# Routed experts on gathered rows, in place of all experts for all tokens

### What does this kernel compute?

```python
scores = sigmoid(einsum('ed,btd->bte', gate_w, x)) + gate_b
weights, indices = top_k(scores, 4)
weights = weights / weights.sum(-1, keepdims=True)
shared_out = silu(x @ w1_shared) * (x @ w3_shared) @ w2_shared
one_hot = jax.nn.one_hot(indices, 16)
router_probs = (weights[..., None] * one_hot).sum(-2)
h1 = einsum('btd,edc->btec', x, w1_routed)
h2 = einsum('btd,edc->btec', x, w3_routed)
h3 = silu(h1 * h2)
experts_out = einsum('btec,ecd->bted', h3, w2_routed)
routed_out = einsum('bted,bte->btd', experts_out, router_probs)
return shared_out + routed_out
```

### What was edited?

The third stage is gone. In the first stage the router also computes, for each token and each of its four experts, a row in a table of cells in HBM (a cell is 128 rows; 16 cells for each of 16 experts and 16 spare ones, cleared in the first stage). Two matmuls with 0/1 matrices count the tokens before each token. GpSimd scatters the normalised rows by indirect DMA, eight for each batch. Between the stages the shared expert is computed for 16 tiles of tokens; then a table says which cell and expert each of 79 tiles has, and the tiles are worked off in ten groups of up to eight: rows are loaded from the cell, transposed, multiplied in plain float32 with the weights of the expert (kept in SBUF, addressed by a register), and stored to the same cell. In the first 16 steps of the attention GpSimd gathers the four rows of each token and VectorE adds them with their probabilities; in the last unit the gate is applied as each batch's attention is complete. The router of the last batch moves from the attention into the shared tiles.

```diff
+            def clear_cells(b):
+                sp.wait_ge(zeros_made, 1)
+                after(sp, cells_cleared, 16 * b)
+                sp.dma_start(rows_dram.rearrange("(e c p q) d -> c p e (q d)", e=NE + 1, c=NB, p=P)[b],
+                             zeros[:].unsqueeze(1).to_broadcast([P, NE + 1, 2 * D])).then_inc(cells_cleared, 16)
...
-            with sp.Fori(0, NB - 1) as b:
+            for b in range(NB - 1):
                 store_norm(b)
+                if b + 3 < NB:
+                    clear_cells(b + 3)
             sp.wait_ge(yT0_ps, NB)
             for b in range(NB - 1):
                 load_norm(b)
+            for e in range(10):
+                load_expert(e)
             store_norm(NB - 1)
             load_norm(NB - 1)
+            for e in range(10, NE):
+                load_expert(e)
+            def load_rows(i, j, cell):
+                after(sp, xg_ps, i - GROUP + 1)
+                sp.dma_start(xg[:, j, :], cells_dram[bass.ds(cell, 1)].rearrange("a p d -> p (a d)"))\
+                  .then_inc(xg_loaded[j], 16)
+            def store_rows(i, j, cell):
+                sp.wait_ge(y2_sb, NS + i + 1)
+                sp.dma_start(cells_dram[bass.ds(cell, 1)].rearrange("a p d -> p (a d)"), y2[:, j, :])\
+                  .then_inc(y2_stored[j], 16)
...
+            sp.wait_ge(tables_made, 1)
+            sp.wait_ge(cells_sent, 16 * TT * TOPK * NB)
+            c = cells(0, GROUP)
+            for j in range(GROUP):
+                load_rows(j, j, c[j])
+            with sp.Fori(1, NG1 - 1) as g:
+                c = cells(GROUP * (g - 1), 2 * GROUP)
+                for j in range(GROUP):
+                    load_rows(GROUP * g + j, j, c[GROUP + j])
+                    store_rows(GROUP * (g - 1) + j, j, c[j])
...
# TensorE
+            def positions(b, bank, totals=False):
+                pe.wait_ge(route, 19 * b + 8)
+                m, before_tile = (v[:].rearrange("p t e -> p (t e)") for v in (r_m, r_cum))
+                pe.matmul(bank[:, 0:TT * NE], strict_b[:], m, start=True, stop=False)
+                last = pe.matmul(bank[:, 0:TT * NE], ones_b[:], before_tile, start=False, stop=True)
...
+            def shared_up(m):
+                after(pe, u2_sb, m - 1)
...
+                for k in range(KD):
+                    pe.matmul(o, xT1h[:, k, c], w[0][:, k, :], start=k == 0, stop=False)
+                    pe.matmul(o, xT1h[:, k, c], w[1][:, k, :], start=False, stop=False)
+                    last = pe.matmul(o, xT1l[:, k, c], w[0][:, k, :], start=False, stop=k == KD - 1)
+                last.then_inc(up2_ps, 1)
+            def rows_T(i, j):
+                pe.wait_ge(xg_loaded[j], ...)
+                after(pe, xT_sb, i - 1)
+                for k in range(KD):
+                    last = pe.transpose(six[:, j % 2, k * P:(k + 1) * P], xg[:, j, k * P:(k + 1) * P], ident[:])
+                last.then_inc(xg_ps, 1)
+            def weights(e, first, count):
+                return experts[:, bass.ds(e, 1), first:first + count].rearrange("p a n -> p (a n)")
+            def expert_up(m, i, j, e):
+                pe.wait_ge(u2_sb, m - 1)
+                pe.wait_ge(xT_sb, i + 1)
+                for k in range(KD):
+                    last = pe.matmul(banks[j % 2][:, 0:2 * HE], xT[:, j % 2, k, :], weights(e, k * 2 * HE, 2 * HE),
+                                     start=k == 0, stop=k == KD - 1)
+                last.then_inc(up2_ps, 1)
+            def hidden_T(m, r):
+                pe.wait_ge(z2_sb, m + 1)
+                after(pe, zT_sb, m - 1)
+                for c in range(2):
+                    last = pe.transpose(six[:, 2 + r, c * P:(c + 1) * P], z2[:, r, c * P:(c + 1) * P], ident[:])
+                last.then_inc(z2_ps, 1)
+            def expert_down(m, r, e=None):
+                pe.wait_ge(zT_sb, m + 1)
+                after(pe, y2_sb, m - 1)
+                for c in range(2):
+                    first = KD * 2 * HE + c * D
+                    w = raw[:, 0, first:first + D] if e is None else weights(e, first, D)
+                    last = pe.matmul(six[:, 4 + r, 0:D], zT[:, r, c, :], w, start=c == 0, stop=c == 1)
+                last.then_inc(down2_ps, 1)
...
+            def group(g, first, count):
+                e = experts_of(0 if first else GROUP * g - 2, GROUP if first else GROUP + 2)   # registers
+                e = [None, None, *e] if first else e
+                for j in range(count):
+                    i = GROUP * g + j
+                    m = NS + i
+                    expert_up(m, i, j, e[j + 2])
+                    if not (count < GROUP and j == count - 1):
+                        rows_T(i + 1, (j + 1) % GROUP)
+                    expert_down(m - 2, j % 2, e[j])
+                    hidden_T(m - 1, (j + 1) % 2)
+                return e
+            pe.wait_ge(tables_made, 1)
+            pe.wait_ge(rth_sb, NB)
+            rows_T(0, 0)
+            pe.wait_ge(slot_sb, NB + 1)
+            pe.wait_ge(experts_loaded, 16 * NE)
+            group(0, True, GROUP)
+            with pe.Fori(1, NG1 - 1) as g:
+                group(g, False, GROUP)
...
-            four_chunks(0, True, False)
-            with pe.Fori(1, NC // 4 - 1) as w:
-                four_chunks(w, False, False)
-            four_chunks(NC // 4 - 1, False, True)
...
# ScalarE, for each tile
+            def group(g, first, count, final):
+                for j in range(count):
...
+                    expert_linear(m, j % 2)                     # h2 <- banks[r], 176 columns
+                    if not final or j < count - 1:
+                        rows_T(i + 1, (j + 1) % 2)              # xT <- six, 256 columns
+                    expert_tanh(m, j % 2)                       # th2 <- u2, 176 columns
+                    if first and j < 2:
+                        rows_out(m - 2, j % 2, g1[:, NS - 2 + j, :])
+                    else:
+                        expert_out(i - 2, (j - 2) % GROUP)      # y2 <- six, 256 columns
...
# VectorE, for each tile
+            def group(g, count, final):
+                for j in range(count):
+                    m = NS + GROUP * g + j
+                    expert_hidden(m, j % 2)                     # u2 <- banks[r] * h2
+                    hidden_T(m - 1, (j + 1) % 2)                # zT <- six, 256 columns
+                    expert_silu(m, j % 2)                       # z2 <- (th2 + 1) * u2
...
+            def combine(v):
+                dve.wait_ge(yg_loaded[v % 2], 16 * TOPK * (v // 2 + 1))
+                for k in range(TOPK):
+                    after(dve, g1_sb, TOPK * v + k)
+                    dve.scalar_tensor_tensor(out=g1[:, v, :], in0=yg[:, v % 2, k, :], scalar=prob_all[:, v, k:k + 1],
+                                             in1=g1[:, v, :], op0=ALU.mult, op1=ALU.add).then_inc(g1_sb, 1)
...
# GpSimd
+            def send_rows(b, xn, slots):
+                pool.wait_ge(cells_cleared, 16 * b + 16)
+                pool.wait_ge(slots_sb, b + 1)
+                for tt in range(TT):
+                    for k in range(TOPK):
+                        pool.indirect_dma_start(
+                            out=rows_dram, out_offset=bass.IndirectOffsetOnAxis(ap=slots[:, tt, k:k + 1], axis=0),
+                            in_=xn[:, tt, :], in_offset=None, bounds_check=CELLS * P - 1, oob_is_err=False)\
+                            .then_inc(cells_sent, 16)
+            def batch(b, first, final, send=True):
                 t = b - 1
                 if not first:
                     pool.wait_ge(rs0_sb, b + 1)
+                if not first and send:
+                    send_rows(t - 1, xn1, slots_cur)
                 if not first:
                     residual(t)
                 hidden_lo(b, 0)
...
+            def fetch_rows(v):
+                after(pool, g1_sb, TOPK * (v - 1))
+                for k in range(TOPK):
+                    pool.indirect_dma_start(
+                        out=yg[:, v % 2, k, :], out_offset=None, in_=rows_dram,
+                        in_offset=bass.IndirectOffsetOnAxis(ap=slots_all[:, v, k:k + 1], axis=0),
+                        bounds_check=CELLS * P - 1, oob_is_err=False).then_inc(yg_loaded[v % 2], 16)
+            pool.wait_ge(down2_ps, NS + NTILE)
...
+            fetch_rows(0)
             unit_pair(0, True)
```

More of the change, by code:

```diff
@@ L270, in _, with cells @@
                 load_norm(b)
+            for e in range(10):
+                load_expert(e)
             store_norm(NB - 1)
             load_norm(NB - 1)
+            for e in range(10, NE):
[8 more added lines that the diff above has]
+                  .then_inc(y2_stored[j], 16)
+            def cells(first, count):
+                return nc.values_load_multi_w_load_instructions(
+                    tile_cell[0:1, first:first + count] if isinstance(first, int) else tile_cell[0:1, bass.ds(first, count)],
+                    engines=[mybir.EngineType.SP], min_val=0, max_val=CELLS - 1,
```

(166 more changed lines are left out.)

635 lines of the change are left out of this document (270 added, 365 removed).

### What does the profiler show before the change?

How to read it: one execution, slowest core, us unless ns; L and a number is a source line. 1 busy time by engine, 2 the same in 40 slices (tenths; PEclk the granted TensorE clock), 3 DMA queues, 4 the chain that set the end, 5 groups by cost and what they waited for, 6 DMA issues and landing times. The chain is left out here.

```text
span 1508.0 us, 26791 instructions
## 1 busy us (share of the span) xinstructions
PE 1425.8 (95%) x10032; PEld 1251.1 (83%) x10032; DVE 962.9 (64%) x1700; ACT 675.4 (45%) x1325; POOL 462.9 (31%) x456
## 2 busy tenths in 40 slices
PE   5799899899978999999999999999899999999996
PEld 4588788788867999999899989998788888888885
DVE  5556666566567666666566666666466666666657
ACT  3333333333344555555455444554344444444443
POOL 0121121112133444444344434444123323332331
PEclk9899999999999999999999999999999999999998
DMA  5200000000040000000000000000000001000001
GB/s 182 85 6 11 16 15 16 1 15 15 16 154 1 29 1 29 1 29 2 30 1 29 1 26 1 26 1 1 25 25 25 25 24 40 33 24 24 0 1 56
DMA packets 16360, 39.29 MB, mean 26 GB/s; under 512 B 2048, under 2 KB 10880, under 8 KB 14720
## 3 DMA queue, kind: packets, MB, share of 16 engines
q1 hardware_dynamic: 16256, 37.78, 7.3%
HBM read 31.48 MB, written 6.29 MB: 25 GB/s over the span
## 5 line engine op out<-in xcount | busy, mean ns | idle before, releaser
L1677 POOL TENSOR_TENSOR z1l<-z,z1h 128x512 fp32r<-128x512 f32 x96 | 128.2, 1335 | 300.1 <-ACT z1h L1090 300.1
L1643 POOL TENSOR_TENSOR rstd<-msq,half_pow 128x8 f32<-128x8 f32 x64 | 104.8, 1638 | 211.5 <-DVE msq L1401 211.5
L987 ACT ACTIVATE pT<-six,rstd 128x256 f32<-128x256 f32 x128 | 60.8, 475 | 194.0 <-PE six L634 194.0
L1128 DVE TENSOR_TENSOR yT1l<-six,yT1h 128x512 fp32r<-128x512 f32 x64 | 44.3, 692 | 148.7 <-ACT yT1h L1040 148.7
L1511 DVE TENSOR_TENSOR u<-bank,h 128x512 f32<-128x512 f32 x88 | 60.9, 692 | 118.5 <-ACT h L1081 118.5
L1655 POOL TENSOR_TENSOR pT<-pT,tri_mul 128x512 f32<-128x512 f32 x64 | 81.9, 1280 | 154.6 <-ACT pT L1035 154.6
L1394 DVE TENSOR_TENSOR sq<-xs 128x512 f32<-128x512 f32 x128 | 109.1, 852 | 31.5 <-ACT xs L1000 31.5
L1596 POOL TENSOR_TENSOR hid_l<-hid,hid_h 128x256 fp32r<-128x256 f32 x64 | 48.2, 753 | 237.3 <-ACT hid_h L862 237.3
L595 PE MATMUL bank<-bw_h,xT1h 128*128 128x512 f32 x256 | 107.9, 422 | 9.9 <-issue 5.6
L1090 ACT ACTIVATE z1h<-z 128x512 fp32r<-128x512 f32 x96 | 60.8, 633 | 116.3 <-DVE z L1528 100.9
L597 PE MATMUL bank<-bw_l,xT1h 128*128 128x512 f32 x256 | 102.0, 398 | 0.0
(11 more groups left out here) (232 smaller groups left out, 4616.1 us busy)
## 6 DMA issues: line engine op xcount, KB each, us to landing
raw<-pack_moe_dram SPq DMA_DIRECT2D x12, 896.0 KB, 4.5
raw<-pack_attn_dram SPq DMA_DIRECT2D x8, 1024.0 KB, 4.9
raw<-pack_w_dram SPq DMA_DIRECT2D x2, 1024.0 KB, 4.9
xT_scratch<-xT1h_c SPq DMA_DIRECT2D x8, 256.0 KB, 2.1
xT_scratch<-xT1l_c SPq DMA_DIRECT2D x8, 256.0 KB, 2.2
xT1h<-xT_scratch SPq DMA_DIRECT2D x8, 256.0 KB, 4.5
xT1l<-xT_scratch SPq DMA_DIRECT2D x8, 256.0 KB, 4.7
out_dram<-x_all SPq DMA_DIRECT2D x8, 256.0 KB, 2.1
```

The costliest lines, as they stand in the source:

```text
L1643: pool.tensor_tensor(out=rstd[:, r, :], in0=msq[:, r, :], in1=half_pow[:], op=ALU.pow).then_inc(rstd_sb, 1)
L1677: pool.tensor_tensor(out=z1l[:, r, :], in0=z1[:, r, :], in1=z1h[:, r, :].bitcast(F32), op=ALU.subtract).then_inc(z1l_sb, 1)
```

### What were the times without the change?

| | before |
|---|---|
| median of 3 runs | 1516.09 us (1515.32 to 1516.34) |
| the profiled execution's own time | 1509.78 us |
| its span in the trace | 1508.0 us |
| TensorE matmul busy | 1425.8 us (95%), 10032 instructions |
| TensorE weight load busy | 1251.1 us (83%) |
| VectorE busy | 962.9 us (64%) |
| ScalarE busy | 675.4 us (45%) |
| GpSimd busy | 462.9 us (31%) |
| bytes moved by DMA | 39.29 MB |

### What did the forecast say?

TensorE was taken to bound every stage touched. From 1516 us, 436 went; 225, 33, 20, 12, 10 and 12 were added and 5 taken off: 1387 us. Predicted 1385 us, with 1335 to 1435 holding it 8 times in 10.

### Faster or slower?

The kernel now needs 7.1% less time.

| | before | after |
|---|---|---|
| median | 1515.7 us (4 runs) | 1406.2 us (4 runs, 1404.8 to 1410.6) |
| span of the profiled execution | 1508.0 us | 1408.8 us |
| TensorE matmul busy | 1425.8 us | 1272.3 us |
| GpSimd busy | 462.9 us | 473.7 us |
| bytes moved by DMA | 39.29 MB | 112.07 MB |

The ratio of after to before is 0.9294, with a 95% interval of 0.9276 to 0.9313: 7.1% faster, 109.5 us by the medians.

A forecast was written before the change was run, and what follows sets the result against it.

The forecast's parts named there:

- the stage that went: Expert stage on all tokens, at the kernel's end: 436 us, all on the path that sets the end, all removed.
- The tiles: New expert stage: 79 tiles at 2.5 us of TensorE work, 195 us, or 225 us with register loads.
- The 30 us for register loads: Expert tiles: ten groups load expert and cell numbers into registers, TensorE's sequencer runs dry; estimated 30 us.
- the shared tiles and the handover: Between first layer and expert tiles: 16 shared tiles of 2.0 us, 33 us; tables, last scatter and loads, estimated 20 us.
- the longer router, the scatters and the clearing together: First layer, where TensorE has little to spare: together they add an estimated 12 us.
- gathers on GpSimd: First 16 attention steps: GpSimd also issues four gathers each step, adding 10 us.
- the new end: End of the kernel: the last additions and stores cost 12 us.
- the old handover: Handover of the kernel before: about 5 us, which goes.
- The way to a slower kernel that the prediction named: Expert tiles over 4.5 us, by register loads, dynamic addresses or the ScalarE-VectorE chain; 1557 us at 5 us; chance slower 0.04.

### Why was the prediction right, and where it was not?

The main cause of the gain is that routing leaves few tiles; a tile is 128 rows, all for one expert. In place of 96 chunk steps, which did every expert for every token in 433 us, TensorE does 16 tiles for the shared expert and 79 expert tiles in 279 us. Each expert tile costs 2.80 us: with 32 of the 79 tiles left out the kernel took 1316.6 us, 89.6 less than with all. At that price the 256 tiles that would be every expert on every token would take an estimated 717 us (256 x 2.80), far more than the stage that was removed; the new form by itself is no gain, the number of tiles is. (The chunk steps had used each weight tile on 512 tokens at a time.)

The forecast's sum came to 1387 us and the kernel took 1406.2, inside the stated range. By the two traces the sum was 30 us too hopeful: 20 in the first layer, 6 in the attention, 3 because the stage that went was 433 us and not 436, and 1 in the tiles. The medians differ by 19, as the kernel before was profiled in a faster execution than its median.

**The tiles: right.** The forecast made a tile from the matmuls' and transposes' own durations, 2.5 us, and 79 of them with the loading of registers 225 us. The stage took 225.8, and a tile in full swing 2.49. The 30 us for register loads were an estimate; with the experts' numbers as constants the stage took 199.8 us, so they cost 26. They show as a stop of up to 2 us at the head of each group of eight tiles but the first, and at four of the nine such stops as 3 us and more of matmuls at the lower clock behind it (a tile of 3.9 us, then one of 2.9, then 2.5). The forecast of 53 us for the shared tiles and the handover was met, but in part by luck, as 20 of it were an estimate: TensorE was busy 38.6 of the 53 us and idle 14.4, of which it stood 7.5 while VectorE made the tables, before the last shared tiles.

**The first layer: mis-sized.** The prediction gave 12 us to the longer router, the scatters and the clearing together, with no working behind the number; it grew by 32.4. The scatters are nearly all of it. Without those of the first six batches the kernel took 1381.0 us and the layer ended 27.7 us earlier; with twice the bytes of zeros written it took 1405.7 us, no more than before the doubling. Eight scatters in a row take 10 us, and in their course VectorE stood for up to 7.3 us and ScalarE for up to 5.9, then TensorE for want of them, and its clock was granted at 0.91 in such a stretch. Of the 27.7 us, 15.6 were stops of TensorE and 12.0 were longer busy time, with the clock granted at 0.96 over the layer in place of 0.98. With one scatter behind each of eight subtractions that GpSimd does in a batch, all of them still made, the kernel took 1390.0 us and the layer ended 18.8 us earlier, 7.5 by shorter stops and 11.2 by shorter busy time. That second part does not belong to the spreading alone: in the kernel with the experts' numbers as constants, whose first layer was not edited and kept its bursts, busy time was 10.3 us shorter as well. The Trainium skill says in "DMA: Bandwidth & Descriptors", section "SWDGE vs HWDGE vs iDMA", that for a DMA issued from GpSimd a core of that engine computes the descriptors in software; the trace agrees that a scatter occupies GpSimd, 0.97 to 1.04 us each in that burst. What in a burst holds up ScalarE and VectorE is not settled. In the batch looked at most closely they went on 3.9 to 4.0 us after the matmuls whose results they read had ended, so it was not that the results were still to be made.

**The attention: the size nearly right, the reason wrong.** The prediction had 10 us for gathers on GpSimd, 12 for the new end and 5 off for the old handover, 17 in all; the stage grew by 22.8. The first 16 steps grew by 17.6 us, from 158.0 to 175.6, not by 10. But with 56 of the 64 gathers left out the kernel took 1404.7 us, so GpSimd's time was not it. A step lasts about 11 us in the first 16, and 9.6 later. What the gathers bring is VectorE's additions, 2.9 us in a step, ahead of the copy of the keys that the scores wait for; that these lengthen the step is the reading of the trace.

The way to a slower kernel that the prediction named, a tile of over 4.5 us, did not come near: the chain through ScalarE and VectorE kept inside the time that TensorE needs for its own work.

### What carries over to other kernels?

Price a routed stage by its tiles, including the padding tiles, from the durations of the same forms elsewhere in the trace, and add for each loop turn that loads registers a stop and, at some of them, the slow clock behind it (26 us over ten groups here); constants, or fewer and larger groups, buy that back. Idle time on GpSimd is not free room for a burst of indirect transfers: spread them (1390.0 in place of 1406.2 us here), and look whether the other engines stand still while they are issued. When a stage changes length though nothing in it was edited, compare TensorE's busy time for the same matmuls before looking for a cause in the edit: it may be the clock. When data comes back by a gather, ask which engine consumes it and what stands behind that work in its order, not only who issues the gather.

### What did the runs show of the hardware?

An indirect transfer of 128 rows of 1 KB took one slot of about 1.28 us on GpSimd (0.97 us of it busy, 0.3 between). Writing 71 MB of zeros beside the first layer, with the DMA engines' busy share at 1.04 and 394 GB/s for 50 us, left TensorE's work as it was. Stops of TensorE of up to 2 us, at full clock before them, were followed by the lower clock at four of nine group starts, and by no change at the other five. Where it fell (granted 0.50 from 603.3 to 606.5 us), a tile's down-projection took 1.91 us in place of 1.03 and a pair of transposes 0.63 in place of 0.38. In a burst of eight scatters, ScalarE and VectorE went on 3.9 to 4.0 us after the modelled end of the matmuls they read; without the scatters no such wait stands in the first layer.
